# Cross-network recommendation kernel: the seventh tile of field pairs in 64 rows with two groups side by side, a new order of the start, four DMAs for a fan

### What does this kernel compute?

```python
e = jnp.stack([tbl_0[ids[:, 0]], ..., tbl_38[ids[:, 38]]], axis=1)      # (512, 39, 16)
x0 = h = e
outs = []
for W in (W0, W1):                       # W0: (128, 39*39, 1), W1: (128, 39*128, 1)
    Hout, P, _ = W.shape
    Hk = h.shape[1]
    Wr = W[:, :, 0].reshape(Hout, x0.shape[1], Hk)
    h = jnp.einsum('bfd,bqd,hfq->bhd', x0, h, Wr)
    outs.append(h)
z = jnp.sum(jnp.concatenate(outs, axis=1), axis=2)                      # (512, 256)
h = jnp.concatenate([z, dense_ctx], axis=1)                             # (512, 272)
h = jnp.maximum(h @ W_top1 + b_top1, 0.0)                               # 512 wide
h = jnp.maximum(h @ W_top2 + b_top2, 0.0)                               # 256 wide
y = h @ W_top3
```

### Which lines change?

The pairs of fields are covered differently: each fan is now a list of four first fields, 39 rows for each of the first three and 11 or 3 rows for the fourth. The first tile has 128 rows, the sixth 120, and the seventh 64 instead of 78. The seventh is formed by two VectorE operations, one for groups 0 and 2 on the partitions 0 to 63 and one for groups 1 and 3 on 64 to 127, and its matmuls for two groups run on the two halves of TensorE's rows, into different banks, after the six other tiles of both groups. The layer's sums lie in pairs of banks and are kept in two halves a step. A fan's stack is made by four DMAs. ScalarE makes the selection matrices and the ones instead of VectorE. One-hot rows of both batch tiles are made before the first lookup; five lookups of the second batch tile instead of three come before the first step and the other two after it; W0's two halves are added after the lookups; W1 is loaded in two parts, the second after the first batch tile's gathers have landed; the plains of step 1 are all copied by SyncE's queue; the dummy matmuls of the start are 14 and 4 instead of 12 and 8 transposes.

```diff
--- before.py
+++ after.py
@@ -23,26 +23,32 @@
 BTILES = BATCH // P
 
 
+
 BLOCKS = 3
 ROWS = BLOCKS * FIELDS
 PLAIN = (0, 3, 6, 9)
-FANS = (9, 21)
-TILES = ((0, 0, 3), (0, 1, 3), (0, 2, 3), (0, 3, 3), (1, 3, 3), (1, 2, 3), (1, 1, 2))
+FANS = ((2, 18, 19, 28), (3, 14, 17, 11))
+MORE = (11, 3)
+HALF = P // 2
+TILES = ((0, 0, ROWS + MORE[0]), (0, 1, ROWS), (0, 2, ROWS), (0, 3, ROWS), (1, 3, ROWS), (1, 0, ROWS + MORE[1]), (1, 1, HALF))
 NT = len(TILES)
+
+NF = NT - 1
 FAN0_PAIRS = sum(fan == 0 for fan, _, _ in TILES)
 
 
-def covered_differences():
-
-    out = []
-    for fan, plain, blocks in TILES:
-        for j in range(blocks):
-            gap = (FANS[fan] + j - PLAIN[plain]) % FIELDS
-            out.append(min(gap, FIELDS - gap))
-    return sorted(out)
-
-
-assert covered_differences() == list(range(FIELDS // 2 + 1))
+def fan_field(fan, r):
+
+    return (FANS[fan][r // FIELDS] + r % FIELDS) % FIELDS
+
+
+def covered_pairs():
+
+    return sorted(tuple(sorted((fan_field(fan, r), (PLAIN[plain] + r) % FIELDS)))
+                  for fan, plain, rows in TILES for r in range(rows))
+
+
+assert covered_pairs() == [(a, b) for a in range(FIELDS) for b in range(a, FIELDS)]
 
 
 CHUNKS = 4
...
@@ -113,20 +119,24 @@
 
 
 
-LOOK_EARLY = 3
-LOOK_MORE = (3, 4, 5)
-LOOK_LAST = (2, 2, 6)
-SELECT_LATE = {(1, 6): (3, 4), (2, 6): (5,), (3, 0): (6,)}
-WARM = (12, 8)
-
-
-PLAIN_ACT = {1: (3,), 2: (1, 2, 3), 3: (1, 2, 3)}
-
-
-def gram_at(s):
-
-
-    return 3 if s == 1 else 1
+LOOK_EARLY = 5
+LOOK_MORE = (5, 6)
+SELECT_LATE = {(1, NT - 1): LOOK_MORE}
+WARM = (14, 4)
+
+
+PLAIN_ACT = {2: (1, 2, 3), 3: (1, 2, 3)}
+
+
+W1_EARLY = 20
+
+
+def grams_at(s):
+
+
+    if s % CHUNKS == 0 or s == 1:
+        return {}
+    return {1: 0, 3: 1} if s == 2 else {1: s - 1}
 
 
 def build(nc, ids, ids_small, tables, image, dense, w0a, w0b, w1, wt1, b1, wt2, b2, wt3, out):
...
@@ -337,6 +362,11 @@
 
         def pair_slot(s, n):
             return pair_at(s, n) % PAIR_RING
+
+        def half_pairs(s, h):
+
+
+            return pairs[h * HALF:(h + 1) * HALF, pair_slot(s, NF), 0:2 * P]
 
         def top1_last_bank(m):
 
...
@@ -391,10 +423,10 @@
                     sp.wait_ge(pair_formed, NT * (s - 1))
 
                 def make_fan(fan):
-                    for j in range(BLOCKS):
-                        first = FANS[fan] + j
-                        sp.dma_start(fan_stack(fan, s, slice(j * FIELDS, (j + 1) * FIELDS)),
-                                     turned_cols(t, c, slice(first, first + FIELDS))
+                    for j, first in enumerate(FANS[fan]):
+                        n = FIELDS if j < BLOCKS else MORE[fan]
+                        sp.dma_start(fan_stack(fan, s, slice(j * FIELDS, j * FIELDS + n)),
+                                     turned_cols(t, c, slice(first, first + n))
                                      ).then_inc(stack_in[s % 2][len(PLAIN) - 1 + fan], 16)
 
                 make_fan(0)
...
@@ -512,19 +574,18 @@
                         cols_bank(t, half)[:, 0:2 * GROUPS * FIELDS].rearrange("p (g f) -> p g f", f=FIELDS),
                         ACT.Copy, scale=own[:, b:b + 1]).then_inc(xdiag_kept, 1)
 
-            def keep_rows(s):
-
-                act.wait_ge(tile_used, NT * (s + 1))
-                if s == 0:
-                    for g in range(GROUPS):
-                        last = nc.scalar.activation(h1_rows[:, 0, g, :], SIDE[g][:, 0:P], ACT.Copy)
-                    last.then_inc(rows_kept, 1)
+            def keep_rows(s, p):
+
+                act.wait_ge(rows_done, 2 * s + p + 1)
+                if s >= 2 and p == 0:
+
+                    act.wait_ge(gram_done, s - 1)
+                if s == 0 and p == 0:
+                    nc.scalar.activation(h1_rows[:, 0, 0, :], SIDE[0][:, 0:P], ACT.Copy)
+                    nc.scalar.activation(h1_rows[:, 0, 1, :], SIDE[1][:, 0:P], ACT.Copy).then_inc(rows_kept, 1)
                     return
-                if s >= 2:
-
-                    act.wait_ge(gram_done, s - 1)
-                nc.scalar.activation(h1_rows[:, s % 2, :, :], L[s % 2][:].rearrange("p (g q) -> p g q", q=HID),
-                                     ACT.Copy).then_inc(rows_kept, 1)
+                nc.scalar.activation(h1_rows[:, s % 2, 2 * p:2 * p + 2, :], couple(s, p)[:, 0:2, 0:P], ACT.Copy
+                                     ).then_inc(rows_kept, 1)
 
             def keep_gram(s):
 
...
@@ -728,12 +794,22 @@
                 else:
                     dve.wait_ge(x_kept, kept_act(t))
                     dve.wait_ge(x_kept_dve, kept_dve(t))
-                at = pair_at(s, n)
-                if at >= PAIR_RING:
-
-                    dve.wait_ge(tile_used, at - PAIR_RING + 1)
-                nc.vector.tensor_tensor(pairs[0:rows, pair_slot(s, n), :], plain_stack(plain, s, slice(0, rows)),
-                                        other, ALU.mult).then_inc(pair_formed, 1)
+                if s >= 2 and n < NF:
+
+                    dve.wait_ge(tile_used, NF * (s - 2) + n + 1)
+                elif s >= 2:
+
+                    dve.wait_ge(rows_done, 2 * (s - 1))
+                one = plain_stack(plain, s, slice(0, rows))
+                if n < NF:
+                    nc.vector.tensor_tensor(pairs[0:rows, pair_slot(s, n), :], one, other, ALU.mult
+                                            ).then_inc(pair_formed, 1)
+                    return
+                for h in range(2):
+                    last = nc.vector.tensor_tensor(half_pairs(s, h).rearrange("r (p q) -> r p q", q=P),
+                                                   one.rearrange("r (p h q) -> r p h q", h=2, q=P)[:, :, h, :],
+                                                   other.rearrange("r (p h q) -> r p h q", h=2, q=P)[:, :, h, :], ALU.mult)
+                last.then_inc(pair_formed, 1)
 
             def keep_gram(s):
 
@@ -786,38 +862,16 @@
                 nc.vector.tensor_scalar(hid2[:, m, :], top2_bank(BTILES - 1, m), b2_sb[:, m:m + 1], 0.0, ALU.add, ALU.max
                                         ).then_inc(last2_kept_dve, 1)
 
-            for i in range(NS):
-                mark_rows(0, i)
-            dve.wait_ge(own_done, 1)
-            for slot in range(2):
-                for b in range(SHARE):
-                    nc.vector.tensor_copy(x_diag[:, slot, :, FIELDS, b],
-                                          own[:, b:b + 1].to_broadcast([P, CHUNKS * GROUPS])).then_inc(ones_done, 1)
-            for i in range(2):
-                nc.vector.tensor_copy(ident_twice[:, i * FIELDS:(i + 1) * FIELDS], ident[0:FIELDS, 0:FIELDS]
-                                      ).then_inc(ident_doubled, 1)
-            dve.wait_ge(ident_doubled, 2)
-            for fan in range(len(FANS)):
-                first = ident_twice[:, FANS[fan]:FANS[fan] + 1]
-                window = bass.AP(tensor=first.tensor, offset=first.offset,
-                                 ap=[list(first.ap[0]), [1, BLOCKS], [1, FIELDS]])
-                nc.vector.tensor_copy(fan_pick[:, fan, :].rearrange("p (j f) -> p j f", f=FIELDS), window
-                                      ).then_inc(fan_picked, 1)
-            for plain in range(1, len(PLAIN)):
-                first = ident_twice[:, PLAIN[plain]:PLAIN[plain] + 1]
-                window = bass.AP(tensor=first.tensor, offset=first.offset,
-                                 ap=[list(first.ap[0]), [0, BLOCKS], [1, FIELDS]])
-                nc.vector.tensor_copy(plain_pick[:, plain - 1, :].rearrange("p (j f) -> p j f", f=FIELDS), window
-                                      ).then_inc(fan_picked, 1)
+            for t in range(LOOK_TILES):
+                for i in range(NS):
+                    mark_rows(t, i)
             for l in range(NL):
                 select(0, l)
-            for i in range(NS):
-                mark_rows(1, i)
-            dve.wait_ge(w0_in, 32)
-            nc.vector.tensor_tensor(w0_t[0:ROWS, :, :], w0_a, w0_b, ALU.add).then_inc(w0_kept, 1)
             for l in range(LOOK_EARLY):
                 select(1, l)
             repeat_fields(0)
+            dve.wait_ge(w0_in, 32)
+            nc.vector.tensor_tensor(w0_t[:], w0_a, w0_b, ALU.add).then_inc(w0_kept, 1)
             for r in ROUNDS_DVE:
                 keep_turned(0, r)
 
...
@@ -962,36 +1004,66 @@
                     last = nc.tensor.matmul(DENSE_BANKS[m][:], wt1_d[rows, :], dense_t[rows, :], start=True, stop=True)
                 last.then_inc(dense_done, 1)
 
+            def last_tile(s, p, out):
+
+
+                for h in range(2):
+                    rows = slice(h * HALF, (h + 1) * HALF)
+                    last = nc.tensor.matmul(out[h], half_pairs(s, h)[:, p * P:(p + 1) * P], w0_t[rows, NF, :],
+                                            start=False, stop=True)
+                last.then_inc(rows_done, 1)
+
             def first_step():
 
 
                 pe.wait_ge(w0_kept, 1)
-                for n in range(NT):
-                    rows = TILES[n][2] * FIELDS
```

(198 more changed lines are left out.)

18 lines of the change are left out of this document (8 added, 10 removed).

### What did one profiled run look like?

The page is one execution under the profiler, slowest core; times in us unless marked ns, Lnnn a source line. Parts: engine busy times, 40 slices in busy tenths (PEclk is TensorE's granted clock), DMA queues, the critical chain, the costliest instruction groups (busy, mean ns, idle before and its releaser), DMA issues.

```text
span 230.3 us, 5249 instructions
## 1 busy us (share of the span) xinstructions
PE 216.4 (94%) x2164; PEld 202.9 (88%) x2164; DVE 124.4 (54%) x231; ACT 49.2 (21%) x112; POOL 115.0 (50%) x122
## 2 busy tenths in 40 slices
PE   3495989999999999999999999999999999999996
PEld 2393966999989999999999999999999999999895
DVE  6689857787172346676323567663235668630001
ACT  0007123023213601212136012121360112122002
POOL 5777777777777777777777777720000000000000
PEclk9997697999999999999999999999999999999999
DMA  6599105745001265455012655540015554300000
GB/s 186 151 310 434 40 6 161 211 134 150 7 6 11 49 187 183 128 157 177 6 10 49 188 180 164 161 133 0 3 49 179 185 156 154 119 3 0 0 3 0
DMA packets 16555, 25.52 MB, mean 111 GB/s; under 512 B 4269, under 2 KB 6818, under 8 KB 16404
## 3 DMA queue, kind: packets, MB, share of 16 engines
q1 hardware_dynamic: 11658, 20.99, 28.1%
q0 software_dynamic: 3648, 0.94, 4.5%
q10 hardware_dynamic: 1226, 3.26, 4.4%
HBM read 7.20 MB, written 0.00 MB: 31 GB/s over the span
## 4 chain that ended last, share of the span: by engine, by line
PE 87%; DVE 5%; DMA 4%; issue 2%; ACT 1%; ACTq 0%; DVEq 0%
PE layer_bank L990 40%; PE tower_bank L1055 16%; PE gram_bank L1034 7%; PE gram_bank L900 4%; DMA image_sb<-image 4%; PE gram_bank L973 2%; PE tower_bank L1121 2%; PE layer_bank L931 2%; DVE chosen L691 1%; DVE pairs L735 1%; PE turn_bank L1012 1%; PE tower_bank L1068 1%; PE tower_bank L1067 1%; PE gram_bank L951 1%; PE layer_bank L973 1%
## 5 line engine op out<-in xcount | busy, mean ns | idle before, releaser
L432 POOL DMA_INDIRECT x<-tbl,idx x114 | 114.1, 1001 | 35.9 <-issue 34.4
L990 PE MATMUL layer_bank<-w_t,pairs 117*128 117x128 f32 x840 | 100.7, 278 | 0.3
L990 PEld LDWEIGHTS layer_bank<-w_t,pairs 117*128 117x128 f32 x840 | 96.2, 192 | 2.5 <-DVE pairs L735 0.9
L735 DVE TENSOR_TENSOR pairs<-stacks 117x512 f32<-117x512 f32 x90 | 58.0, 688 | 13.8 <-DMA stacks<-x_turned 11.9
L1055 PE MATMUL tower_bank<-lookup_space,w_t 128*128 128x128 f32 x312 | 35.8, 274 | 0.0
L1055 PEld LDWEIGHTS tower_bank<-lookup_space,w_t 128*128 128x128 f32 x312 | 35.1, 189 | 0.3
L746 DVE COPY lookup_space<-gram_bank 128x320 f32<-128x320 f32 x32 | 14.2, 486 | 24.5 <-PE gram_bank L1034 23.1
L735 DVE TENSOR_TENSOR pairs<-x_turned,stacks 117x512 f32<-117x512 f32 x15 | 10.4, 693 | 17.5 <-DMA stacks<-x_turned 16.6
L526 ACT ACTIVATE h_rows<-layer_bank 128x512 f32<-128x512 f32 x15 | 9.0, 597 | 49.9 <-PE layer_bank L990 49.9
L537 ACT ACTIVATE lookup_space<-gram_bank 128x320 f32<-128x320 f32 x32 | 12.2, 435 | 30.0 <-PE gram_bank L1034 27.4
L1034 PE MATMUL gram_bank<-x_diag,h_rows 32*128 32x80 f32 x512 | 18.1, 278 | 0.0
(11 more groups left out here) (112 smaller groups left out, 156.7 us busy)
## 6 DMA issues: line engine op xcount, KB each, us to landing
stacks<-x_turned SPq DMA_DIRECT2D x38, 234.0 KB
stacks<-x_turned SPq DMA_DIRECT2D x90, 78.0 KB
w_t<-w SPq DMA_DIRECT2D x1, 2496.0 KB, 12.6
x<-tbl,idx POOLq DMA_INDIRECT x114
stacks<-x_turned ACTq DMA_DIRECT2D x7, 234.0 KB
image_sb<-image ACTq DMA_DIRECT2D x1, 880.0 KB, 8.2
image_sb<-image ACTq DMA_DIRECT2D x1, 640.0 KB, 5.0
wt_sb<-wt SPq DMA_DIRECT2D x1, 512.0 KB, 5.6
```

The lines of the kernel that those rows point to most:

```text
L432: nc.gpsimd.indirect_dma_start(out=x2[:, t % 2, f * DIM:(f + 1) * DIM], out_offset=None, in_=tables[f], in_offset=bass.IndirectOffsetOnAxi ...
L735: nc.vector.tensor_tensor(pairs[0:rows, pair_slot(s, n), :], plain_stack(plain, s, slice(0, rows)), other, ALU.mult).then_inc(pair_formed, 1)
L990: last = nc.tensor.matmul(L[s % 2][:, g * P:(g + 1) * P], pairs[0:rows, pair_slot(s, n), g * P:(g + 1) * P], w0_t[0:rows, n, :], start=(n ...
```

### How long did it take before?

| | |
|---|---|
| time, median of 3 runs | 231.07 us (230.28 to 232.27) |
| profiled execution, its own time | 232.16 us |
| its span, granted clock | 230.3 us, 0.978 |
| TensorE busy | 216.4 us, 94% |
| VectorE busy | 124.4 us, 54% |
| GpSimd busy | 115.0 us, 50% |
| ScalarE busy | 49.2 us, 21% |
| chain that ended last | TensorE 87%, VectorE 5%, DMA 4%, issue 2% |

### What did the forecast say?

TensorE, 94% busy, was taken as the bound. Start -2.6, first tile -1.8, two middle tiles +1.2, last tile +3.0 made -0.2 us; with 0.5 us for the clock, 231.4 us, range 226.5 to 235.

### Faster or slower?

The edit cost 3.5% of the run time.

The changed kernel took 241.63 us (median of 4 runs, 238.17 to 244.34) against 231.67 us for the kernel before. The ratio is 1.0353 with a 95% interval of 1.0186 to 1.0521: slower by 3.5%, though the interval leaves open whether by more than 2%.

The account below looks back on a forecast made before the run.

Parts of the forecast that it names:

- a gain of 7.2 us: Seventh tile's half-row matmuls on TensorE: about 0.45 us saved in each of 16 chunks, 7.2 us in all.
- The halves should truly overlap: Seventh tile's paired matmuls overlap like the gram's side-by-side 32-row ones (0.033 us each), saving about 0.45 us a chunk.
- SyncE issues 11 instead of 9 per chunk: Fan copies on SyncE's queue: four DMAs a fan, 0.8 us per issue, 8.8 us against a chunk of about 7 us.
- the forecast's own waits: TensorE waiting for late products: 2.4 us in each of two batch tiles (+1.2 us net), 4.8 in the last (+3.0).
- the landing, put at 1.9 us everywhere: After a chunk's last DMA issue: landing 1.9 us, then one product 0.7 us, before TensorE can use it.
- the clock, put at 0.5 us: TensorE's clock falling in the new waits: 0.5 us added to the total.
- Start: 2.6 us.: Before and between the first chunks: first transposes about 1 us earlier, fewer lookup records 1.6 us less, 2.6 us saved.
- The strongest way to end faster: Short extra DMAs issue or land much quicker than 0.8 us, waits vanish: 221.5 us; chance of faster 0.28.

### Why was the prediction wrong?

The forecast was 231.4 us (226.5 to 235); the kernel took 241.6 us. It named the issues of SyncE as a cost that eats the gain, and that was right, though it made the waits too small. It took the half-row matmuls for a gain of 7.2 us, and that was wrong in its sign: they cost time.

The main cause. Two costs were added to a start that did gain. Of the changed kernel only two runs, 238.2 and 241.5 us, can be compared (median 239.8 us), so a difference against it is known to some 4 us; the larger figure of each pair below comes from kernels whose runs agree better. The fourth DMA of each fan: with three DMAs a fan again, at the same bytes, the time fell from 239.8 to 233.1 us, and with the seventh tile on whole rows in both kernels from 237.2 to 228.0 us, so the two extra issues a chunk cost 6.7 to 9.2 us. The half-row matmuls: with the seventh tile on whole rows and nothing else changed the time fell from 239.8 to 237.2 us, and where no wait for stacks covers them, from 233.1 to 228.0 us, so they cost 2.6 to 5.1 us. With both undone, the rest of the change gave 228.0 us against 231.9 us before, a gain of 3.9 us. From 228.0 us the half rows lead to 233.1 us and the fourth DMA on top to 239.8 us. Each of the two costs 2.5 us less when the other is there. That the longer chunks then hide a part of the waits is the likely reason: with four DMAs a fan the third batch tile took 47.85 us with half rows and 47.33 us with whole rows, 0.5 us and not the 1.4 us of four longer chunks.

The clock may have a part in the 5.1 us. The profiled executions of the two kernels with three DMAs lie 5.7 us apart (spans of 231.3 us with half rows and 225.6 us with whole rows). Of this 1.1 us lies in the first chunk, where TensorE's granted clock from 38 to 42 us was 0.64 and 1.00; the other 4.6 us lie behind it, where the clock is 1.00 in both.

Point by point:

- "The halves should truly overlap: about 0.45 us saved in each of 16 chunks." The overlap is real: four further half-row records cost 0.23 us where four whole-row ones cost 0.45 us. The step that failed was to put the change between whole and half rows at nothing; the overlap was read from the gram, where such a change is spread over 32 records. Each time TensorE goes from whole rows to half rows, or back, about 0.19 us of the stream is lost (12 whole-row records take 1.53 us behind half rows and 1.34 us behind whole ones), and the new order has four such changes more in a chunk: 4 x 0.19 = 0.76 us lost against 8 x 0.055 = 0.44 us saved, +0.32 us; a chunk without waits went from 7.51 to 7.86 us, +0.35 us. Over 16 chunks 0.32 us make 5.1 us. The chain of the kernel before had it to be read: 14 layer records behind a gram took 1.76 us, 14 behind the tower's whole-row matmuls 1.56 us:

```profile
60.06 1.76 PE layer_bank L990 x14
...
141.48 1.56 PE layer_bank L990 x14
```

  The Trainium skill names such a cost in TensorEngine Tiling (Array Packing), section Key Properties: "Mode switching requires drain". The trace agrees that a change costs time, 0.19 us each. Whether it is a drain or a weight load that can't be hidden (the loads are recorded with 0.18 to 0.19 us too) no run here tells apart.
- "SyncE issues 11 instead of 9 per chunk at 0.8 us, 8.8 us against a chunk of about 7 us." Right, and shown: eleven issues took 8.8 us with no wait between them, more than the chunk's 7.5 to 7.9 us, and SyncE's queue holds 28% of the chain; nine took 7.3 us.
- The size of the waits. Had the chunk kept its 7.5 us, the forecast's own waits (2.4, 2.4 and 4.8 us, each less the 1.35 us by which TensorE would have come earlier) give 1.05 + 1.05 + 3.45 = 5.55 us for the last three batch tiles. Measured, with whole rows in both kernels: from one batch tile's transposes to the next 48.63 and 47.33 us with four DMAs a fan, 45.98 and 46.0 us with three, and from the last ones to the end 69.1 against 64.1 us, so 2.65 + 1.33 + 5.0 = 9.0 us. The terms that were too small are the landing, put at 1.9 us everywhere, and the clock, put at 0.5 us. In the second batch tile one landing took 4.03 us, and the waits added 2.65 us instead of 1.05. In the last one the records behind the wait took 4.64 us instead of 3.04 us at the lower clock, 1.6 us more. In the changed kernel's own trace a landing of 4.18 us came before a wait behind which the granted clock fell to 0.50, and that alone cost 3.15 us. Why these landings were slow, and why the clock fell behind some waits and not others, stays open.
- "Start: 2.6 us." Too small. With the two costs undone, the second batch tile's transposes came 4.76 us earlier (69.54 against 74.30 us). The first ones came only 0.1 us earlier. The first chunk ended 1.8 us earlier, since TensorE's granted clock from 38 to 42 us was 1.00 instead of 0.62; the lookups between chunks take 1.36 us (10 records) instead of 3.0 us (22); and before, a chunk stood behind a late lookup's selection on VectorE (42 records from 62.37 to 68.35 us, 5.98 us instead of 4.88), which is no longer there. The forecast had only the lookups and 1 us for the first transposes, and named the clock nowhere in this place. That gain of the clock isn't certain: with the same start, three DMAs and half rows the clock there was 0.64, the transposes came at 71.33 us, and so 3.0 us and not 4.76 us were gained (0.7 us of this difference are half rows). The W0 sum, the one-hot order and the warm-up matmuls were not tried one by one, so what decides where the clock is low stays open.
- The strongest way to end faster was that short DMAs issue or land much quicker (its 7.2 + 2.6 us off 231.1 us are 221.3 us, not 221.5). They don't issue quicker: pieces of 3 rows take 0.69 us, of 11 rows 0.74 us, of 39 rows 0.74 to 0.80 us and plains of 117 rows 0.76 to 0.81 us.

The windows that show the clock at the start (us, TensorE busy and instructions, granted clock, DMA share, GB/s), before:

```profile
38.00:42.00 4.00, 4.00 (x24) 0.62 0.68 194
```

after:

```profile
38.00:42.00 4.00, 4.00 (x38) 1.00 0.73 216
```

and with three DMAs a fan and half rows:

```profile
38.00:42.00 4.00, 4.00 (x26) 0.64 0.72 206
```

### What carries over to other kernels?

Before a matmul is split into side-by-side parts, count how often the stream changes between whole and part rows: here a change cost 0.19 us and a pair of groups saved 0.22 us, so a pair placed alone between whole-row work, with two changes, loses. Many part-row matmuls in one stretch, as in the gram, share the two changes.

Count DMA issues as work of the issuing engine: if issues per step times the time of one exceed the step, the pieces must be merged; here pieces of 3 rows took nearly as long to issue as pieces of 117.

A change with several parts may hide a good one: the rest of it, by its start, was worth 3.9 us here. The kernel that showed this leaves out a part of the pairs, though, so no run has that gain with the whole layer computed; the new start on the kernel before, with its 78-row tile and three DMAs a fan, was not run.

### What did the runs show of the hardware?

An issue of a copy within the on-chip memory cost SyncE's queue 0.69 us for 3 rows and 0.76 to 0.81 us for 117, and one piece of 50 rows instead of pieces of 39 and 11 took one such time. The Trainium skill, in DMA: Bandwidth & Descriptors, section Issuing engines are not separate DMA queues, calls the sequencer's time to start a DMA usually small beside the DMA itself; here 0.8 us stood against landings of 1.87 to 4.18 us, so a single issue is indeed the smaller part, but eleven in a row, 8.8 us, set the pace.

Further half-row matmuls cost 0.057 us a record against 0.112 us on whole rows, almost a factor of two, but a lone group of four records took 0.42 us against 0.45 us, and the whole-row records behind it 0.19 us more.

TensorE's granted clock fell to its lower level (0.50) behind one of the changed kernel's waits, after a stretch with TensorE busy for 2 of 3 us; the same records took 3.15 us longer there.
